# Closing order of a DeepFM kernel: the last six units written out by hand, with more spare matmuls

## The chip, the cores and the metric

The kernel runs on one core of a Trainium2 chip. The metric is the time on the device in microseconds (us) for one execution, as the median of several.

## The reference, cut to what matters

Each of 2048 samples has 26 categorical fields. Row `idx[b, f]` of field f holds two embeddings of 16 numbers (one for the FM part, one for the dense part) and one linear weight.

```python
f_ix = jnp.arange(F)[None, :]
linear_term = fm_bias + lin_w[f_ix, idx].sum(axis=1)
e = fm_emb[f_ix, idx]                       # 2048 x 26 x 16
s = e.sum(axis=1)
fm_out = linear_term + 0.5 * ((s * s).sum(axis=-1) - (e * e).sum(axis=(1, 2)))
d = dnn_emb[f_ix, idx].reshape(B, F * E)
h = jax.nn.relu(d @ W1 + b1)                # 416 -> 64
h = jax.nn.relu(h @ W2 + b2)                # 64 -> 32
dnn_out = (h @ W3 + b3)[:, 0]
return jax.nn.sigmoid((jnp.stack([fm_out, dnn_out], axis=1) @ Wf + bf)[:, 0])
```

## The kernel before, in words

The three tables of a field lie side by side in one table of rows (`in_rows`, 33 numbers each). Four fields are fetched for every sample ("direct"). Of the other 22 fields most indices are at or above the tables' last row, and such a sample takes that last row by a matmul; the few that don't are collected by a preamble on DVE and PE (up to about 60 us) into 45 columns of 128 rows ("pool"). A column serves samples of one or two *halves*; a half is 256 samples, there are eight (0 to 7). A pair (column, half) is a *visit*.

GpSimd (POOL in the profile) issues one indirect DMA after another (`fetch`, L427): 128 rows each, in the order of the list `FETCHES`. Its last ten are the columns 40 to 44, one fetch of tile 14, three of tile 15, and the last field of tile 15 (`last_field`).

The work behind the fetches is cut into N = 37 *units*, in the order of landing (`UNITS`). The last six are: 31 (visits of columns 40 and 41), 32 (columns 42 and 43), 33 (column 44 alone), 34 (direct fields of tile 14), 35 (three direct fields of tile 15) and 36 (the last field of tile 15). Unit 30 is the direct part of tiles 12 and 13, which closes half 6. All go through these stages:

- DVE, `unit(k)`: waits until the rows have landed, then makes what the transposes need (for visits the spread and the squares, L814 to L820; for direct ones L831 to L836; for unit 36 `square_field`, L842 and L844).
- PE, `turn(k)`: matmuls that bring the rows to their samples and transpose them into the PSUM bank `xt[k % 2]` (L933 for visits, L921 direct, L925 last field). It waits until the copy of unit k - 2 has emptied the bank.
- ACT, `keep(k)`: for direct units first a copy of the rows into `direct_wide` (L1057), for which `turn(k)` waits; then the copy of the bank into `x[k % 2]` (L1067).
- PE, `first(k)`: the product of x with the first layer's weights, added to the half's sums (L976 visits, L960 direct, L968 last field). Where a half opens, two products of the table `left_wide` follow (L946).

When the last unit of a *part* is in (`FINAL`), its closing steps follow. Part 6 (tiles 12 and 13) closes with unit 30, part 7 (tile 14) with unit 34, part 8 (tile 15) with unit 36. The steps: ACT `end_first` (relu into h1, L1072) and DVE `end_fm` (L851, L854), both from the sums; PE `second` (L990); ACT `end_second` (L1078); PE `third` (L998), which needs `end_fm` as well; ACT `end_third` (sigmoid into y, L1086). When all nine parts are in y, SP stores it.

Each engine carries out its instructions in the order in which they are written, and waits on semaphores between them. Up to unit 34 a loop sets that order; PE's reads

```python
for k in range(N - 2):
    turn(k)
    if k:
        first(k - 1)
    if k - 2 in FINAL:
        second(FINAL.index(k - 2))
    if k - 3 in FINAL:
        third(FINAL.index(k - 3))
```

ACT's loop is `keep(k)`, then `end_first` of a part closed by k - 1, `end_second` by k - 2, `end_third` by k - 3; DVE's is `unit(k)`, then `end_fm` of a part closed by k - 2. So part 6 closes while the units 31 to 33 run. Behind the loop the rest is written out, with `stay_busy(n)`: n spare bf16 matmuls of 512 columns into the bank `tables` that nobody reads (L1004).

Of the kernel before, what the change touches and what calls it, by code (L numbers as in the profile page):

```python
# [6 lines left out]
P = 128  # L7
# [10 lines left out]
def deepfm_kernel(nc, r_idx, rows_dram, fm_bias, W1, b1, W2, b2, W3, b3, Wf, bf, out, V, DIRECT):  # L18
# [83 lines left out]
    PARTS = PIECES  # L102
# [3 lines left out]
    FETCHES, UNITS, waiting = [], [], []  # L106
# [15 lines left out]
    N = len(UNITS)  # L122
# [10 lines left out]
    FINAL = []  # L133
# [3 lines left out]
    assert sorted(set(FINAL)) == FINAL and UNITS[N - 3][1] == len(PIECES) - 2  # L137
    assert all(k + 3 <= N - 3 for k in FINAL[:-2])
    assert all(FINAL[h] < OPENS[h + 4] for h in range(NH - 4)) and OPENS[LATE] > LEFT_AT + 1
    AHEAD = 4  # L140

    with ExitStack() as ctx:
# [318 lines left out]
        def _(dve):  # L461
# [404 lines left out]

            for k in range(N - 2):
                if k == EARLY:
                    match_samples(0)
                    match_samples(1)  # L870
                unit(k)
                if k == EARLY + 2:
                    make_ends()
                if k == LEFT_AT:
                    dve.wait_ge(left_zeroed, 1)
                    left = dve.value_load(left_i[0:1, 0:1], min_val=0, max_val=B * S)
                    with dve.If(left > 0):
                        add_left()
                    dve.sem_inc(left_ready, 1)
                if k - 2 in FINAL:  # L880
                    end_fm(FINAL.index(k - 2))
            end_fm(len(PARTS) - 2)
            unit(N - 2)
# [4 lines left out]
        def _(pe):  # L888
# [112 lines left out]

            def stay_busy(n):
                for _ in range(n):
                    nc.tensor.matmul(tables[:], lhsT=ones_b[:], rhs=to_slot[:, 0:512 // P, :].rearrange("p s c -> p (s c)"),  # L1004
                                     start=True, stop=True)

            for k in range(N - 2):
                turn(k)
# [4 lines left out]
                if k - 3 in FINAL:  # L1013
                    third(FINAL.index(k - 3))
            first(N - 3)
            stay_busy(1)
# [4 lines left out]
            turn(N - 2)  # L1021
            stay_busy(1)
            turn(N - 1)
            first(N - 2)
            first(N - 1)
# [6 lines left out]
        def _(act):  # L1032
# [55 lines left out]

            for k in range(N - 2):
                keep(k)  # L1090
# [4 lines left out]
                if k - 3 in FINAL:  # L1095
                    end_third(FINAL.index(k - 3))
            end_first(len(PARTS) - 2)
            end_second(len(PARTS) - 2)
# [43 lines left out]
```

## Time and profile before

| | us |
|---|---|
| median of 3 runs | 148.81 (148.77 to 149.69) |
| the profiled execution | 149.19 |
| its span, from the first to the last instruction | 147.5 |
| POOL's last fetch is issued at | 136.25 |
| the last matmul that is needed starts at | 144.01 |

| engine | busy us | share of the span |
|---|---|---|
| PE, matmul | 81.1 | 55% |
| DVE | 114.0 | 77% |
| ACT | 33.9 | 23% |
| POOL | 103.5 | 70% |

Times in the trace count from the start of the span. The profiled execution took 149.19 us in all, 1.69 us of them outside its span. A line of the timeline gives start, length, engine, line of the program, operation and tiles, and in brackets how long the engine had been idle before and what ended that. On PE one fp32 matmul of the program stands as two in the trace (x2), and the length of a group reaches to the end of its last one, so that the start of the next can lie before that end.

### The profile page before, as it was taken

The page shows a single profiled execution, that of the slowest core. Times are in us where ns is not written, and L with a number is a line of the kernel's source. Part 1 is how long each engine was busy: PE and PEld are TensorE (multiplying, and loading weights), DVE is VectorE, ACT ScalarE, POOL GpSimd, SP SyncE. Part 2 cuts the span into 40 slices and gives each one's busy share as a digit, 9 for nine tenths or more (in the row PEclk, how much of TensorE's full clock was granted, in tenths as well). Part 3 has the DMA queues.
Part 4 walks back from the last instruction along what each step waited for, and adds up shares of the span by engine and source line. Part 5 has one row for each costly group of instructions (what it writes and reads, how often), then busy time and mean ns, then how long its engine had stood idle before and what let it go on. Part 6 is the DMA issues. An engine that isn't in the chain of part 4 may idle for free.

```text
span 147.5 us, 2584 instructions
## 1 busy us (share of the span) xinstructions
PE 81.1 (55%) x455; PEld 55.1 (37%) x455; DVE 114.0 (77%) x423; ACT 33.9 (23%) x75; POOL 103.5 (70%) x120
## 2 busy tenths in 40 slices
PE   0010000003303020799797599899979999569791
PEld 0000000002202010577574476577646767435330
DVE  3699999999999999999993897977949974264320
ACT  3300000000000000223233144354442344224340
POOL 5887777777777777777777777777777777777200
PEclk9999999999999999999999999999999999999998
DMA  3233211111111111111111111111111111111000
GB/s 78 15 54 65 44 15 19 17 14 14 14 13 13 18 15 14 16 18 14 14 16 16 16 18 14 14 16 14 14 14 15 13 17 19 18 14 14 9 0 7
DMA packets 8113, 2.82 MB, mean 19 GB/s; under 512 B 6247, under 2 KB 8071, under 8 KB 8093
## 3 DMA queue, kind: packets, MB, share of 16 engines
q0 software_dynamic: 3392, 1.80, 12.5%
q10 hardware_dynamic: 2928, 0.44, 1.7%
q1 hardware_dynamic: 1773, 0.38, 1.5%
q14 instruction: 16, 0.13, 0.3%
q8 instruction: 4, 0.07, 0.2%
HBM read 2.60 MB, written 0.01 MB: 18 GB/s over the span
## 4 chain that ended last, share of the span: by engine, by line
POOL 64%; issue 22%; PE 7%; DMA 3%; ACT 1%; DVE 1%; POOLq 0%; DVEq 0%
POOL direct L427 36%; POOL pool L427 28%; DMA pool<-in_rows,pool_row 2%; PE sums L976 1%; DMA idx_first<-in_r_idx 1%; PE xt L933 1%; PE end_bank L990 1%; PE end_bank L998 1%; PE xt L921 1%; PE sums L960 1%; PE tables L1004 1%; ACT h L1072 1%; ACT ends L1078 0%; POOLq L445 0%; PE sums L968 0%
## 5 line engine op out<-in xcount | busy, mean ns | idle before, releaser
L427 POOL DMA_INDIRECT direct<-in_rows,direct_row x60 | 58.0, 967 | 19.0 <-issue 18.0
L427 POOL DMA_INDIRECT pool<-in_rows,pool_row x45 | 42.5, 945 | 13.7 <-issue 13.7
L933 PE MATMUL xt<-to_sample,pool 128*114 128x256 f32 x106 | 28.7, 392 | 4.6 <-DVE pool L820 4.6
L1067 ACT COPY x<-xt 114x512 f32<-114x512 f32 (+3 forms) x37 | 19.2, 520 | 40.5 <-PE xt L933 28.1
L976 PE MATMUL sums<-x,w_win 114*82 114x256 f32 x106 | 27.7, 379 | 0.0
L799 DVE TENSOR_SCALAR to_sample<-tables,sample 128x256 f32<-128x256 f32 x53 | 25.2, 476 | 0.0
L933 PEld LDWEIGHTS xt<-to_sample,pool 128*114 128x114 f32 x106 | 17.4, 177 | 12.2 <-issue 6.5
L976 PEld LDWEIGHTS sums<-x,w_win 114*82 114x82 f32 x106 | 15.8, 151 | 5.5
L814 DVE TENSOR_TENSOR pool<-tables,pool 128x192 f32<-128x192 f32 (+1 forms) x27 | 9.5, 351 | 6.4 <-DMA pool<-in_rows,pool_row 2.9
L851 DVE TENSOR_SCALAR fm_line<-sums,fm_scale,fm_shift 18x256 f32<-18x256 f32 (+1 forms) x9 | 4.6, 511 | 12.2 <-PE sums L960 4.2
L1057 ACT COPY direct_wide<-direct 128x128 f32<-128x128 f32 (+2 forms) x9 | 2.6, 286 | 49.5 <-issue 48.9
L654 DVE TENSOR_TENSOR to_slot<-slot_i,tables 128x3072 bf16<-128x3072 uint32 x4 | 13.4, 3347 | 0.0
L921 PE MATMUL xt<-ident,direct_wide 128*114 128x128 f32 x32 | 7.1, 351 | 10.9 <-DVE direct_wide L836 8.2
L797 DVE TENSOR_SCALAR tables<-tables,got_field 128x6 f32<-128x6 f32 x53 | 11.8, 223 | 0.0
L921 PEld LDWEIGHTS xt<-ident,direct_wide 128*114 128x114 f32 x32 | 5.2, 224 | 13.8 <-issue 11.6
L898 PE MATMUL sums<-ones,left_over 128*1 128x1 f32 x2 | 0.2, 164 | 17.9 <-DVE left_over L645 17.9
L903 PE MATMUL xt<-moved,to_slot 128*128 128x48 bf16 x48 | 2.3, 215 | 8.6 <-DVE moved L658 8.6
L898 PEld LDWEIGHTS sums<-ones,left_over 128*1 128x1 f32 x2 | 0.1, 80 | 18.5 <-DVE left_over L645 18.5
L893 PE MATMUL sums<-pooled,later 128*128 128x352 bf16 x1 | 0.5, 453 | 10.6 <-DVE pooled L559 10.6
L1078 ACT ACTIVATE ends<-end_bank,b2c 32x256 f32<-32x256 f32 (+1 forms) x9 | 4.0, 441 | 8.1 <-PE end_bank L990 8.1
L820 DVE TENSOR_REDUCE pool<-squares 128x2 f32<-128x32 f32 (+1 forms) x27 | 5.1, 187 | 0.9
L960 PE MATMUL sums<-x,w_direct 114*82 114x256 f32 (+1 forms) x18 | 5.7, 399 | 0.0
(150 smaller groups left out, 115.8 us busy)
## 6 DMA issues: line engine op xcount, KB each, us to landing
direct<-in_rows SPq DMA_DIRECT2D x288, 0.1 KB
direct<-in_rows ACTq DMA_DIRECT2D x96, 0.1 KB
direct<-in_rows,direct_row POOLq DMA_INDIRECT x60, 2.5
pool<-in_rows,pool_row POOLq DMA_INDIRECT x45, 2.4
w_win<-in_W ACTq DMA_DIRECT2D x17, 24.0 KB
idx<-in_r_idx SPq DMA_DIRECT2D x1, 208.0 KB, 3.3
w_rows<-in_W SPq DMA_DIRECT2D x1, 88.0 KB
single_at<-single_byte SPq DMA_DIRECT2D x3, 0.5 KB, 2.6
```

The source lines that it names most:

```text
L427: nc.gpsimd.indirect_dma_start(out=rows, out_offset=None, in_=rows_dram, in_offset=bass.IndirectOffsetOnAxis(ap=numbers, axis=0)).then_inc ...
L654: nc.vector.tensor_tensor(to_slot[:, mine, :], slot_i[:, mine].unsqueeze(2).broadcast_to([P, SLOTS, P]), sample_no[:, 0:P].unsqueeze(1).br ...
L797: step(nc.vector.tensor_scalar(field_is[m % AHEAD][:, j, :], sample_no[:, 0:WIN], float(low(c, h)), got_field[:, c:c + 1], ALU.add, ALU.is ...
L799: ins = nc.vector.tensor_scalar(to_sample[:, m % AHEAD, j, :], sample_no, float(SPAN * h), sample[:, c:c + 1], ALU.add, ALU.is_equal)
L814: nc.vector.tensor_tensor(pool[:, slots, X_SPREAD].rearrange("p c (w e) -> p c w e", e=E), field_is[m % AHEAD][:, 0:n, :].unsqueeze(3).bro ...
L820: nc.vector.tensor_reduce(pool[:, slots, X_SQ], squares[m % 2][:, 0:n], AX.X, ALU.add).then_inc(squares_made, 1)
L851: step(nc.vector.tensor_scalar(fm_line[terms, at], sums(h, terms, t, n), fm_scale[terms, 1:2], fm_shift[terms, 0:1], ALU.mult, ALU.add))
L921: last = nc.tensor.matmul(xt[k % 2][0:D_ROWS, j * P:(j + 1) * P], lhsT=direct_wide[:, t + j, :], rhs=ident[:], start=True, stop=True)
L933: last = nc.tensor.matmul(xt[k % 2][0:X_ROWS, j * SPAN:(j + 1) * SPAN], lhsT=pool[:, v, TURN], rhs=to_sample[:, m % AHEAD, j, :], start=Tr ...
L960: last = nc.tensor.matmul(sums(h, all_rows, t, tiles), lhsT=w1_direct[:], rhs=x[k % 2][0:D_ROWS, 0:tiles * P], start=k == OPENS[h], stop=h ...
L976: last = nc.tensor.matmul(sums(h, all_rows, HT * h, HT), lhsT=w1_win[:, LOWS.index(low(c, h)), :], rhs=x[k % 2][0:X_ROWS, j * SPAN:(j + 1) ...
L1067: nc.scalar.copy(x[k % 2][0:rows, 0:width], xt[k % 2][0:rows, 0:width]).then_inc(x_kept, 1)
```

## The change

The loops of PE, ACT and DVE now end ahead of unit 31 (`NEAR = N - 6`), and what follows is written out (`BEYOND` is part 6). On PE the product of unit 30 comes ahead of the transposes of unit 31; part 6's `second` and `third` come close behind; the transposes of the units 32 and 33 stand side by side, then their products, then the transposes of unit 34. In the last part `first(35)` comes ahead of `turn(36)`. On ACT `end_first(6)` is ahead of `keep(31)`, `end_second(6)` and `end_third(6)` are both ahead of `keep(32)`. On DVE `end_fm(6)` is ahead of `unit(32)`. `stay_busy` can now write to an `xt` bank, after a wait until the bank is empty. Five spare matmuls are added: two ahead of `turn(31)`, one ahead of `turn(32)`, one ahead of `first(34)`, one between `turn(36)` and `first(36)`.

```diff
@@ DVE
-            for k in range(N - 2):
+            for k in range(NEAR):
...
+            unit(NEAR)
+            end_fm(BEYOND)
+            unit(NEAR + 1)
+            unit(NEAR + 2)
+            unit(N - 3)
             end_fm(len(PARTS) - 2)
             unit(N - 2)
             square_field()
@@ PE
-            def stay_busy(n):
+            def stay_busy(n, where=tables):
                 for _ in range(n):
-                    nc.tensor.matmul(tables[:], lhsT=ones_b[:], rhs=to_slot[:, 0:512 // P, :].rearrange("p s c -> p (s c)"),
+                    nc.tensor.matmul(where[:], lhsT=ones_b[:], rhs=to_slot[:, 0:512 // P, :].rearrange("p s c -> p (s c)"),
                                      start=True, stop=True)
 
-            for k in range(N - 2):
+            for k in range(NEAR):
                 turn(k)
                 if k:
                     first(k - 1)
...
+            first(NEAR - 1)
+            pe.wait_ge(x_kept, NEAR - 1)
+            stay_busy(2, xt[NEAR % 2])
+            turn(NEAR)
+            second(BEYOND)
+            first(NEAR)
+            third(BEYOND)
+            pe.wait_ge(x_kept, NEAR)
+            stay_busy(1, xt[(NEAR + 1) % 2])
+            turn(NEAR + 1)
+            turn(NEAR + 2)
+            first(NEAR + 1)
+            first(NEAR + 2)
+            turn(N - 3)
+            stay_busy(1)
             first(N - 3)
             stay_busy(1)
             second(len(PARTS) - 2)
@@ PE
             stay_busy(2)
             turn(N - 2)
             stay_busy(1)
+            first(N - 2)
             turn(N - 1)
-            first(N - 2)
+            stay_busy(1)
             first(N - 1)
@@ ACT
-            for k in range(N - 2):
+            for k in range(NEAR):
...
+            end_first(BEYOND)
+            keep(NEAR)
+            end_second(BEYOND)
+            end_third(BEYOND)
+            keep(NEAR + 1)
+            keep(NEAR + 2)
+            keep(N - 3)
             end_first(len(PARTS) - 2)
```

Three places show it in the built program. The first is PE, from the transposes of unit 31 to the product of unit 34; `sums2` is the bank of half 6, `sums3` that of half 7, `xt1` and `xt0` are the banks of the transposes. Before:

```order
L933 MATMUL xt1<-to_sample,pool 114x256 x2
L960 MATMUL sums2<-x0,w1_direct 82x256
L933 MATMUL xt0<-to_sample,pool 114x256 x2
L976 MATMUL sums3<-x1,w1_win 82x256 x2
L990 MATMUL end_bank<-h1,w2 32x256
L933 MATMUL xt1<-to_sample,pool 114x256
L976 MATMUL sums3<-x0,w1_win 82x256 x2
L998 MATMUL end_bank<-out_weights,ends 128x1 x2
L921 MATMUL xt0<-ident,direct_wide 114x128
L976 MATMUL sums3<-x1,w1_win 82x256
L960 MATMUL sums3<-x0,w1_direct 82x128
```

The same stretch of PE in the changed kernel, as far as the transpose of unit 34:

```order
L971 MATMUL sums2<-x0,w1_direct 82x256
L1015 MATMUL xt1<-to_slot,ones_b 128x512 x2
L944 MATMUL xt1<-to_sample,pool 114x256 x2
L1001 MATMUL end_bank<-h1,w2 32x256
L987 MATMUL sums3<-x1,w1_win 82x256 x2
L1009 MATMUL end_bank<-out_weights,ends 128x1 x2
L1015 MATMUL xt0<-to_slot,ones_b 128x512
L944 MATMUL xt0<-to_sample,pool 114x256 x2
L944 MATMUL xt1<-to_sample,pool 114x256
L987 MATMUL sums3<-x0,w1_win 82x256 x2
L987 MATMUL sums3<-x1,w1_win 82x256
L932 MATMUL xt0<-ident,direct_wide 114x128
```

The product into `sums2` and the closing steps in `end_bank` moved up, the transposes of unit 32 moved behind them, and both products into `sums3` now stand ahead of unit 34's transpose.

The second place is PE's end, the units 35 and 36 (`last_field` is the source of unit 36). Before:

```order
L1004 MATMUL tables<-to_slot,ones_b 128x512 x2
L921 MATMUL xt1<-ident,direct_wide 114x128
L1004 MATMUL tables<-to_slot,ones_b 128x512
L925 MATMUL xt0<-ident,last_field 34x128
L960 MATMUL sums3<-x1,w1_direct 82x128
L968 MATMUL sums3<-x0,w1_field 82x128
```

The same end of PE in the changed kernel:

```order
L1015 MATMUL tables<-to_slot,ones_b 128x512 x2
L932 MATMUL xt1<-ident,direct_wide 114x128
L1015 MATMUL tables<-to_slot,ones_b 128x512
L971 MATMUL sums3<-x1,w1_direct 82x128
L936 MATMUL xt0<-ident,last_field 34x128
L1015 MATMUL tables<-to_slot,ones_b 128x512
L979 MATMUL sums3<-x0,w1_field 82x128
```

The product of unit 35 changed places with the transpose of unit 36, and one spare matmul stands between that transpose and its product.

The third place is ACT, from the copy of unit 31 to that of unit 34 (`h1`, `ends` and `y` are the outputs of the three closing steps of part 6). Before:

```order
L1067 COPY x1<-xt1 114x512
L1072 ACTIVATE h1<-sums2,b1c 64x256
L1067 COPY x0<-xt0 114x512
L1078 ACTIVATE ends<-end_bank,b2c 32x256
L1067 COPY x1<-xt1 114x512
L1086 ACTIVATE y<-end_bank,const_c 128x2
L1057 COPY direct_wide<-direct 128x64
L1067 COPY x0<-xt0 114x128
```

The same stretch of ACT in the changed kernel:

```order
L1099 ACTIVATE h1<-sums2,b1c 64x256
L1094 COPY x1<-xt1 114x512
L1105 ACTIVATE ends<-end_bank,b2c 32x256
L1113 ACTIVATE y<-end_bank,const_c 128x2
L1094 COPY x0<-xt0 114x512
L1094 COPY x1<-xt1 114x512
L1084 COPY direct_wide<-direct 128x64
L1094 COPY x0<-xt0 114x128
```

The step that writes `y` no longer stands between the copy of unit 33 and the copy into `direct_wide` for unit 34.

## Rows read from the trace of the kernel before

**Rows 1.** The page: the chain that ended last, share of the span by engine

```profile
POOL 64%; issue 22%; PE 7%; DMA 3%; ACT 1%; DVE 1%; POOLq 0%; DVEq 0%
```

**Rows 2.** The chain in order of time: start, us, what

```profile
128.76 2.38 DMA pool<-in_rows,pool_row
```

**Rows 3.** Timeline, the last fetch on POOL

```profile
136.25 0.94 POOL L427 DMA_INDIRECT last_field<-in_rows,direct_row  x1 [0.31 <-issue]
```

**Rows 4.** Timeline from 128.7 to 138.6, PE, ACT and one row of DVE

```profile
128.71 0.60 PE L946 MATMUL sums<-ident,left_wide 128*82 128x128 f32 x4
...
129.89 1.09 PE L933 MATMUL xt<-to_sample,pool 128*114 128x256 f32 x4 [0.58 <-DVE pool L820]
...
130.82 0.60 PE L960 MATMUL sums<-x,w_direct 114*82 114x256 f32 x2
131.02 0.59 ACT L1067 COPY x<-xt 114x512 f32<-114x512 f32 x1 [2.60 <-PE xt L933]
...
131.33 0.36 DVE L814 TENSOR_TENSOR pool<-tables,pool 128x192 f32<-128x192 f32 x1 [1.17 <-DMA pool<-in_rows,pool_row]
...
132.26 1.09 PE L933 MATMUL xt<-to_sample,pool 128*114 128x256 f32 x4 [0.84 <-DVE pool L820]
...
134.15 0.62 PE L990 MATMUL end_bank<-h,w 64*32 64x256 f32 x2
...
134.69 0.69 PE L933 MATMUL xt<-to_sample,pool 128*114 128x256 f32 x2
...
135.22 1.03 PE L976 MATMUL sums<-x,w_win 114*82 114x256 f32 x4
...
136.18 0.60 PE L998 MATMUL end_bank<-out_weights,ends 50*128 50x1 f32 x4
...
136.82 0.26 ACT L1086 ACTIVATE y<-end_bank,const_c 128x2 f32<-128x2 f32 x1 [0.81 <-PE end_bank L998]
136.98 0.24 ACT L1057 COPY direct_wide<-direct 128x64 f32<-128x64 f32 x1
...
137.31 0.45 PE L921 MATMUL xt<-ident,direct_wide 128*114 128x128 f32 x2 [0.53 <-issue]
...
138.11 0.45 PE L960 MATMUL sums<-x,w_direct 114*82 114x128 f32 x2
```

**Rows 5.** Timeline from 140.2 to 142.6, PE and ACT

```profile
140.24 0.61 PE L1004 MATMUL tables<-to_slot,ones_b 128*128 128x512 bf16 x2
140.34 0.26 ACT L1086 ACTIVATE y<-end_bank,const_c 128x1 f32<-128x1 f32 x1 [0.53 <-PE end_bank L998]
140.50 0.22 ACT L1057 COPY direct_wide<-direct 128x48 f32<-128x48 f32 x1
...
140.82 0.45 PE L921 MATMUL xt<-ident,direct_wide 128*114 128x128 f32 x2
...
141.11 0.38 PE L1004 MATMUL tables<-to_slot,ones_b 128*128 128x512 bf16 x1
141.31 0.27 ACT L1067 COPY x<-xt 114x128 f32<-114x128 f32 x1 [0.58 <-PE xt L921]
...
141.42 0.41 PE L925 MATMUL xt<-ident,last_field 128*34 128x128 f32 x2
...
141.75 0.45 PE L960 MATMUL sums<-x,w_direct 114*82 114x128 f32 x2
141.86 0.26 ACT L1067 COPY x<-xt 34x128 f32<-34x128 f32 x1 [0.29 <-PE xt L925]
...
142.17 0.44 PE L968 MATMUL sums<-x,w_field 34*82 34x128 f32 x2
```

**Rows 6.** Windows: stretch, length, busy us of PE, PEld, DVE, ACT, POOL; granted PE clock; DMA share, GB/s

```profile
124.00:127.00 3.00, 1.83 (x8) 1.07 (x8) 0.68 (x3) 1.10 (x3) 2.39 (x3) 1.00 0.18 25
...
140.80:144.80 4.00, 3.21 (x16) 1.50 (x15) 0.69 (x2) 1.51 (x5) 0.00 (x0) 1.00 0.00 0
144.80:147.50 2.70, 0.00 (x0) 0.00 (x0) 0.00 (x0) 0.00 (x0) 0.00 (x0) 0.72 0.06 9
```

More of the change, by code:

```diff
@@ L137, in deepfm_kernel @@
     assert sorted(set(FINAL)) == FINAL and UNITS[N - 3][1] == len(PIECES) - 2
-    assert all(k + 3 <= N - 3 for k in FINAL[:-2])
+    NEAR = N - 6
+    BEYOND = len(PARTS) - 3
+    assert FINAL[BEYOND] == NEAR - 1 and all(k + 3 < NEAR for k in FINAL[:BEYOND])
+    assert all(UNITS[k][0] == "visits" for k in range(NEAR, NEAR + 3))
     assert all(FINAL[h] < OPENS[h + 4] for h in range(NH - 4)) and OPENS[LATE] > LEFT_AT + 1
```

## The prediction

> **What bounds the kernel now.** I read the page's chain first. By engine it is POOL's issuing and the pauses between its issues for most of the span, and only the rest is work on PE, ACT and DVE [rows 1]. The change touches nothing that POOL waits for, so all fetches are issued when they were. What can move is what lies behind the last fetches. The last is issued at 136.25 [rows 3]; the chain gives 2.38 us from the start of such a fetch to its landing [rows 2], so the last rows are there at about 138.6 (an estimate from the two). The span ends at 147.5, hence there is slack in the tail that a better order might take.
>
> Next the timeline, in order of time. Up to 132.26 PE waits for rows: both transposes of visits begin after idle time that DVE's squares end [rows 4], and DVE itself waited for the landing. From 132.26 on this reverses. PE goes without a pause through transposes, product, `second` at 134.15, transpose at 134.69, products at 135.22, `third` at 136.18 [rows 4]. Then ACT: the sigmoid of part 6 at 136.82, and behind it in ACT's order the copy into `direct_wide` at 136.98, for which unit 34's transpose at 137.31 waits; PE is idle 0.53 us there. Unit 34's product starts at 138.11. Behind it comes a fixed ladder: relu, `second`, relu, `third`, sigmoid, copy into `direct_wide` at 140.50, unit 35's transpose at 140.82 [rows 5]. Every rung waits for the one before, so this ladder moves as a block with the product of unit 34. Unit 36's product follows at 142.17, and behind it a second ladder down to the store, which the change leaves alone.
>
> So two numbers decide: when unit 34's transpose starts (A, 137.31 now), and how long it is from unit 35's transpose to unit 36's product (B, 142.17 - 140.82 = 1.35 now).
>
> **Durations on PE, start to start** [rows 4, 5]. Four passes of a full visit unit's transposes 129.89 to 130.82 = 0.93; the transpose of a single visit 134.69 to 135.22 = 0.53, which I also use for the 256-column products of units 30 and 33; a full product 135.22 to 136.18 = 0.96; `second` of 256 samples 134.15 to 134.69 = 0.54. `third` of two tiles is 0.60 long to its end; I take 0.53, since the last matmul's end overlaps the next start by about as much everywhere. Two spare matmuls end 0.61 after their start, one 0.38, so a further one takes 0.23. From a transpose's start to ACT's copy: 129.89 to 131.02 = 1.13, and the copy takes 0.59. From the end of an ACT operation to PE's start I take 0.05.
>
> **A, by hand in the new order.** Unit 29's extra products begin at 128.71; four passes of 128 columns are about half of 0.93, so PE is free at about 129.15 (0.44; an estimate from that row). Unit 30's copy was long done: ACT's idle time before 131.02 is 2.60, so it had ended by 128.42 [rows 4]. The product of unit 30 now runs 129.15 to 129.68 instead of from 130.82. The two spares take PE to 130.14. Unit 31's transposes could start at 129.89, and so lose 0.25: 130.14 to 131.07. ACT's copy: 131.27 to 131.86. `second` of part 6 goes 131.07 to 131.61, in PE's gap; its relu on ACT, no longer than the 0.59 of a wider copy, starts at about 129.8 and is done by 130.4. The product of unit 31 waits for the copy: 131.91 to 132.87. `third`: to 133.40. The spare: to 133.63. Only here come unit 32's transposes, which before started at 132.26, so they are 1.37 late: 133.63 to 134.56; unit 33's to 135.09. ACT copies unit 32 from 134.76 to 135.35 and unit 33 to 135.94. Product of unit 32: 135.40 to 136.36; of unit 33, to 136.88. The copy into `direct_wide` follows ACT's copy of unit 33 and is ready at about 136.2, no sigmoid being ahead of it now. Unit 34's transpose: 136.88, against 137.31. A moves by -0.43.
>
> What was won by taking the sigmoid off this path (0.53 of idle, and the wait for `third`) is mostly eaten by two products that now stand ahead of the transpose where one did, by three spares (0.69), and by the gap for the copy of unit 31, in which PE does only `second`.
>
> DVE: `end_fm` of part 6 moves ahead of unit 32. DVE sat idle 1.17 before 131.33 for the landing [rows 4], so it fits about there; unit 33's squares come earlier, which nobody needs. I cost it at nothing; if it did not fit, unit 32's transposes, held by PE to 133.63, would still cover more than 1 us of lateness. The spare ahead of unit 34's product stands in the 0.8 us in which ACT copies: nothing.
>
> **B, in the new order.** Counted from unit 35's transpose: ACT's copy 0.49 to 0.76 (141.31 and its 0.27), the product of unit 35 at 0.81, unit 36's transpose behind it at 1.10 (a pair of 128-column passes holds PE 0.29, from 140.82 to the spare at 141.11), ACT's copy 0.44 later (141.42 to 141.86) and 0.26 long, to 1.80, the product of unit 36 at 1.85 [rows 5]. Before it was 1.35: B moves by +0.50. The reason: before, unit 36's transpose ran while ACT copied unit 35, and its copy overlapped the product of unit 35; now PE holds the transpose until that product is through. It has nothing to wait for, its rows having landed at about 138.6. The spare behind it lies beside ACT's copy and costs nothing.
>
> **Sum.** -0.43 + 0.50 = +0.07 us. Against the profiled execution's own 149.19 that is 149.26; that execution is 0.38 above the median, and against the median it is 148.88. I forecast 148.9, no change that can be measured: 1% is 1.5 us, and about what a measurement of this kernel can tell from none.
>
> **Bounds.** The spares are the term no row shows in this place. A further one costs 0.23 by the pair [rows 5]; if one between fp32 matmuls costs its whole length of 0.38, the three on the path add 0.45 and A is +0.02. If they hid wholly, A would be -1.12, but only where PE would have waited anyway; with the copy of unit 31 in the path a more likely low end is one of three hidden, -0.66. If unit 29's extra products hold PE to their end at 129.31, A is 0.16 later. B: at least 0.29 (the product's place alone), at most 0.66 (0.21 of waiting for the copy, and the product's full length of 0.45). Both ends: -0.66 + 0.29 = -0.37, and +0.02 + 0.16 + 0.66 = +0.84; from the median 148.4 to 149.7.
>
> The Trainium skill's page "TensorE: Matmul & The Clock Gate", section "Back-to-back issue gap", puts a 512-column bf16 matmul in a real stream at about 131 ns. By that figure, an estimate, the three spares would cost 0.39 and not 0.69, and the sum would be -0.23 in place of +0.07; the pair in the rows, 0.23 for one more, speaks against it, and I go by the pair.
>
> **Rivals.** *Only the head counts* (148.4): A moves by -0.43 and B by nothing, if PE's order in the tail doesn't hold what it seems to. For it: PE is idle in short pauses there. Against it: ACT copied unit 36 directly behind its transpose at 141.86, and the product followed at 142.17; nothing else was later [rows 5]. 10%.
>
> *Spares at their full length* (149.3): +0.07 + 0.45. For it: they change data type and weights twice. Against: the pair. 15%.
>
> *The end follows the landing* (faster, 146.6): if the ladder of part 7 no longer stood ahead of unit 36, its transpose could start near 139.2 (landing at 138.6 and about 0.6 for DVE's squares) in place of 141.42, up to 2.2 less. Against: ACT's copy into `direct_wide` still stands behind part 7's sigmoid [rows 5], and the change leaves that. 5%.
>
> *PE falls to its lower clock in the tail* (slower, 150.9). The chain from 136.9 on has ten needed steps on PE: three transposes, three products, two `second`, two `third`. A pair of 128-column passes holds PE 0.29; at 1.2 in place of 2.4 GHz each would be up to that much longer, some 0.2 for the streaming alone: +2.0. It decides from six or seven of the ten steps on. For it: the granted clock did fall, to a mean of 0.72, in the 2.7 us without any matmul at the end. Against it: it stayed at 1.00 from 124 to 127, where PE was busy only 1.83 of 3.00 us, and at 1.00 in the tail at 3.21 of 4.00 [rows 6]; the change adds work to PE there. 4%.
>
> The same page of the Trainium skill, in its Part 1, holds that an array idle for long enough is put back to half rate; by that rule too added spares can only protect. The trace's 1.00 through a thin stretch agrees, and leaves them nothing to give back.
>
> **Chances.** Forecast 66%, the others 10, 15, 5 and 4. Faster by over 1%: 0.05; within 1%: 0.91; slower by over 1%: 0.04. The range from the bounds, the upper one cut a little since it adds three worst cases: 148.4 to 149.5.
>
> **What the profile of the changed kernel would show.** Unit 30's product at about 129.2; unit 31's transposes at 130.1; unit 32's at 133.6, without idle time before them; unit 34's at 136.9 without a pause for ACT; unit 35's at 140.4; unit 36's at 141.5, behind unit 35's product, and its own product at 142.2 to 142.3, as before. Last sigmoid at about 144.5. I am wrong if unit 34's transpose moves by more than 0.7, if unit 36's product starts less than 1.6 or more than 2.0 behind unit 35's transpose, or if the granted clock in the tail isn't 1.00.

## The result, and the profile after

| us | before | changed |
|---|---|---|
| median of 8 runs each | 149.09 (148.66 to 149.69) | 147.94 (147.58 to 148.38) |
| profiled execution | 149.19 | 148.22 |
| its span | 147.5 | 146.5 |

The ratio is 0.992, with a 95% interval of 0.9892 to 0.9947. The forecast was 148.9 with a range of 148.4 to 149.5: too slow, and the measured time lies below the range. The move is under the 1% that I called measurable, but its interval excludes no change, so the forecast of nothing measurable failed as well.

First where it went. The chain of the page, by engine, hardly differs from [rows 1]:

```profile
POOL 62%; issue 21%; PE 9%; DMA 3%; ACT 2%; DVE 1%; POOLq 0%; DVEq 0%
```

The timeline of the changed kernel, the lines that answer to [rows 3] and [rows 4] (POOL's last fetch, then PE and ACT up to unit 34's product):

```profile
129.22 0.60 PE L971 MATMUL sums<-x,w_direct 114*82 114x256 f32 x2
129.87 0.38 PE L1015 MATMUL xt<-to_slot,ones_b 128*128 128x512 bf16 x1
130.09 1.02 PE L944 MATMUL xt<-to_sample,pool 128*114 128x256 f32 x4
...
131.79 1.09 PE L987 MATMUL sums<-x,w_win 114*82 114x256 f32 x4
132.81 0.60 PE L1009 MATMUL end_bank<-out_weights,ends 50*128 50x1 f32 x4
133.35 0.39 PE L1015 MATMUL xt<-to_slot,ones_b 128*128 128x512 bf16 x1
133.57 1.46 PE L944 MATMUL xt<-to_sample,pool 128*114 128x256 f32 x6
135.27 1.52 PE L987 MATMUL sums<-x,w_win 114*82 114x256 f32 x6 [0.24 <-ACT x L1094]
136.63 0.38 PE L932 MATMUL xt<-ident,direct_wide 128*114 128x128 f32 x2
...
137.37 0.45 PE L971 MATMUL sums<-x,w_direct 114*82 114x128 f32 x2
```

and from the timelines of ACT and POOL:

```profile
135.60 0.26 ACT L1084 COPY direct_wide<-direct 128x64 f32<-128x64 f32 x1
...
136.31 0.94 POOL L433 DMA_INDIRECT last_field<-in_rows,direct_row  x1 [0.30 <-issue]
```

The transposes of unit 31 at 130.09 and of unit 32 at 133.57 stand where the prediction put them (130.14, 133.63). Unit 34's starts at 136.63 and not at 136.88: the three products ahead of it took 1.36 together (135.27 to 136.63), where I had added 0.96 and 0.52.

The end, which answers to [rows 5]:

```profile
140.09 0.45 PE L932 MATMUL xt<-ident,direct_wide 128*114 128x128 f32 x2
140.37 0.38 PE L1015 MATMUL tables<-to_slot,ones_b 128*128 128x512 bf16 x1
140.89 0.45 PE L971 MATMUL sums<-x,w_direct 114*82 114x128 f32 x2
141.26 0.41 PE L936 MATMUL xt<-ident,last_field 128*34 128x128 f32 x2
141.60 0.39 PE L1015 MATMUL tables<-to_slot,ones_b 128*128 128x512 bf16 x1
142.02 0.44 PE L979 MATMUL sums<-x,w_field 34*82 34x128 f32 x2
```

From unit 35's transpose to unit 36's product it is 142.02 - 140.09 = 1.93 (predicted 1.85, before 1.35). So the two terms pull against each other as forecast. The last sigmoid, before and changed:

```profile
144.40 0.26 ACT L1086 ACTIVATE y<-end_bank,const_c 128x1 f32<-128x1 f32 x1 [0.53 <-PE end_bank L998]
```

```profile
144.25 0.26 ACT L1113 ACTIVATE y<-end_bank,const_c 128x1 f32<-128x1 f32 x1 [0.53 <-PE end_bank L1009]
```

That is 0.15 us, or 0.21 when both are counted from the start of POOL's last fetch (7.94 against 8.15 us).

A second trace of each kernel (e11_before_again, e12_after_again) shows how firm that is. In the kernel before it is 8.15 again. In the changed kernel it is 8.24: POOL's last fetch starts 0.55 earlier than in the first trace (135.76), but the last sigmoid only 0.25 (144.00), and unit 34's transpose stands 0.63 behind that fetch and not 0.32. The difference is there at unit 30's transposes already. First trace, then second:

```profile
127.42 0.66 PE L932 MATMUL xt<-ident,direct_wide 128*114 128x128 f32 x4 [1.52 <-DVE direct_wide L842]
```

```profile
127.18 0.66 PE L932 MATMUL xt<-ident,direct_wide 128*114 128x128 f32 x4
136.39 0.38 PE L932 MATMUL xt<-ident,direct_wide 128*114 128x128 f32 x2
```

In the first PE had been idle for 1.52 us until the rows came, in the second it came to them straight from earlier work. The kernel before waits for rows once more at unit 32 (132.26), and falls back into step with POOL there; the changed one doesn't wait again. So on PE and ACT the change is worth between 0.21 earlier and 0.09 later, no gain that both traces show.

The span, however, shrank by 1.0. The rest lies behind the last sigmoid, in the store of 8 KB. In the view of DMA issues the last number is the time from issue to landing; here the changed kernel:

```profile
out<-y SPq DMA_DIRECT2D x1, 8.0 KB, 1.5
```

and the kernel before, in a second trace of it (e11_before_again; the first gave 2.3):

```profile
out<-y SPq DMA_DIRECT2D x1, 8.0 KB, 2.6
```

Neither PE's order nor ACT's touches this store. What does is seen in windows of the second trace of the kernel before (columns as in [rows 6]; the last is what the DMA engines moved, in GB/s):

```profile
142.70:143.95 1.25, 1.00 (x4) 0.23 (x3) 0.68 (x2) 0.71 (x2) 0.00 (x0) 1.00 0.00 0
144.75:146.30 1.55, 0.00 (x0) 0.00 (x0) 0.00 (x0) 0.00 (x0) 0.00 (x0) 0.58 0.12 16
```

and of a second trace of the changed kernel (e12_after_again):

```profile
142.70:143.95 1.25, 1.03 (x5) 0.50 (x5) 0.28 (x1) 0.36 (x1) 0.00 (x0) 1.00 0.06 13
144.75:146.30 1.55, 0.00 (x0) 0.00 (x0) 0.00 (x0) 0.00 (x0) 0.00 (x0) 0.52 0.06 5
```

5 GB/s over 1.55 us are the 8 KB of the store. 16 GB/s over 1.55 us are 25 KB: the store and 16 KB more. In the changed kernel those 16 KB were moved before, between 142.70 and 143.95 (13 GB/s over 1.25 us). They are a packet of the queue that the page calls `q8 instruction: 4, 0.07`, four packets of 16 KB, program code. The trace's packet records, which no view lists one by one, give their starts: before, the fourth starts at 144.90, 0.21 behind the store's issue, and takes 0.88; fifteen of the store's sixteen semaphore increments land by 146.13, the sixteenth at 146.96. In the changed kernel it starts at 142.96, and all sixteen are there by 145.99.

The same records show the link between the two. Of the store's 144 small packets nine are left over in e11_before_again: the others have all started by 145.80, the nine start from 146.18 on, and the code packet ends at 146.20. In e6_pad1 below, which has the widest gap, the others have started by 145.32 and the nine start from 146.09 on, where the code packet ends at 146.10. In all six traces with a slow store the sixteenth increment lands 1.17 to 1.18 us behind the end of the code packet. So a sixteenth of the store waits for that packet; that both sit on one DMA engine is the reading of this, the records don't name the engine.

The Trainium skill's page "Runtime: NRT & Kernel Launch", section "Instruction fetch mechanics", says that each engine's sequencer has its code brought by its own DMA queue in blocks of 16 KiB (256 instructions), in sequence, and that a taken branch to outside the held window forces a fetch of its own. The four packets of 16 KB agree. That this queue is PE's is inferred from e1_pad5 below, where only PE's stream is longer and its packets move. When the fourth is fetched is what the runs below ask.

### The profile page after: what moved, and what is told of

The parts are those of the page before. It is cut to its first block, busy times and chain, and to the rows that moved or that the text cites. A ratio compares the mean times of both kernels' runs of the same rounds, so it can differ in the third digit from the quotient of the medians.

```text
span 146.5 us, 2592 instructions
## 1 busy us (share of the span) xinstructions
PE 81.9 (56%) x458; PEld 55.6 (38%) x460; DVE 113.9 (78%) x423; ACT 33.9 (23%) x75; POOL 103.5 (71%) x120
## 4 chain that ended last, share of the span: by engine, by line
POOL 62%; issue 21%; PE 9%; DMA 3%; ACT 2%; DVE 1%; POOLq 0%; DVEq 0%
POOL direct L433 36%; POOL pool L433 26%; PE sums L987 2%; DMA direct<-in_rows,direct_row 2%; DMA idx_first<-in_r_idx 1%; PE xt L944 1%; ACT x L1094 1%; PE sums L971 1%; PE xt L932 1%; PE end_bank L1009 1%; PE tables L1015 1%; PE end_bank L1001 1%; ACT h L1099 1%; ACT ends L1105 1%; PE xt L1015 0%
```

## The experiments

"Code fetch" is the theory that the gain is mostly the store, which a 16 KB code fetch no longer meets; "schedule" is the rival that the order of the tail made it. Positions are counted from the start of POOL's last fetch, since that start itself moved between 135.70 and 136.49 from run to run. For the kernel before this evens the traces out: the last sigmoid lies 8.09 to 8.19 behind it in its two traces and in e1, e6 and e10, whose tails are the same. For the new head it does so only in part, since PE's leftover work can reach into it: the two traces of the changed kernel differ by 0.30. Times of different batches are compared with care: a ratio is taken against the kernel before of the same batch.

**e1_pad5.** Nothing but the length of PE's stream: five matmuls where PE is idle in the preamble.

```diff
@@ the kernel before, PE
             pe.wait_ge(later_made, 2)
+            for _ in range(5):
+                nc.tensor.matmul(xt[0][:, 0:P], lhsT=ones_b[:], rhs=later[:], start=True, stop=True)
             pe.wait_ge(pooled_made, 1)
```

> The kernel before with nothing changed in its tail: five 128-column matmuls are added where PE idles early on, so PE's instruction stream is as much longer as by the five spares of the change. Theory 'code fetch' (a 16 KB fetch of PE's instructions holds one DMA engine while the result is stored; ten more instructions bring it forward past that moment): last sigmoid unmoved at 144.4, the 16 KB fetch about 1.5 us earlier, the store 1.5 us to landing in place of 2.3, median 148.2 to 148.4 against 149.1. Rival 'schedule' (the order of the tail made the gain): the same as before, 149.0 to 149.2, store 2.3.

Measured: 147.98 against 148.84 in the same batch, ratio 0.9958 (0.9935 to 0.9981). In its trace the code fetch starts at 140.79, 3.15 ahead of the last sigmoid, and the store takes 1.45. The tail is as before: last sigmoid 8.11 behind POOL's last fetch (8.15). I had expected the fetch 1.5 us earlier and a median of 148.2 to 148.4; it came 4.1 earlier in the trace. So without any change of order the kernel gains a good part of what the whole change gained: 0.6 of 1.2 us by the ratios, 0.86 of 1.15 by the medians. That the store itself was what got shorter is seen in SP's waits, here of e1_pad5:

```profile
SPq L142 <- DMA out<-y: 1.1, 1, 1.1
```

and of the kernel before in its second trace:

```profile
SPq L142 <- DMA out<-y: 2.3, 1, 2.3
```

**e2_no_spares.** The change without its five spares.

```diff
@@ the changed kernel, PE
-            pe.wait_ge(x_kept, NEAR - 1)
-            stay_busy(2, xt[NEAR % 2])
...
-            pe.wait_ge(x_kept, NEAR)
-            stay_busy(1, xt[(NEAR + 1) % 2])
...
             turn(N - 3)
-            stay_busy(1)
...
             turn(N - 1)
-            stay_busy(1)
```

> The changed kernel without its five added spare matmuls (the order alone). Theory 'code fetch': unit 34's transpose 0.5 to 0.7 earlier than in the changed kernel (136.0 to 136.1), last sigmoid 143.6 to 143.8, but the fetch falls back on the store, which takes 2.2 to 2.4 to landing: about 148.1. Rival 'schedule': all of the spares' time is won, store 1.5, about 147.3. Rival 'clock' (the spares keep PE at its higher clock): granted clock in the tail under 1.00 and the last sigmoid later than 144.25.

Measured: 148.55 (147.39 to 149.03), ratio 0.9963 (0.993 to 0.9996), where I had said about 148.1. By the median it is slower than the changed kernel (of another batch, and the intervals overlap a little), though its last sigmoid comes earlier, 7.64 against 7.94 and 8.24 behind POOL's last fetch. Its code fetch starts at 143.91, 0.43 behind the last sigmoid, and the store takes 2.46:

```profile
out<-y SPq DMA_DIRECT2D x1, 8.0 KB, 2.5
```

The order alone, without spares, is in these traces worth 0.51 us on PE and ACT (8.15 - 7.64), and with the store as slow as before the time fell by 0.29 (medians) to 0.55 (ratio). The granted clock stayed at 1.00 up to 141 and was 0.95 in the last 3 us; the lengths of its last matmuls (0.40 and 0.35) are those of the changed kernel, so the clock didn't cost it anything yet.

**e3_old_tail.** The change, with unit 36's transpose ahead of unit 35's product again.

```diff
@@ the changed kernel, PE
-            first(N - 2)
             turn(N - 1)
             stay_busy(1)
+            first(N - 2)
             first(N - 1)
```

> The changed kernel with the tail's old order: the transpose of unit 36 ahead of the product of unit 35, all spares kept, so as many PE instructions. My step B: unit 35's transpose to unit 36's product 1.35 to 1.5 in place of 1.93, last sigmoid 0.45 to 0.6 earlier than 144.25. Theory 'code fetch': the fetch still comes well before the store, so the time falls by as much, to 147.3 to 147.5. Rival (the product ahead of the transpose is what pays): slower than the changed kernel, 148.2 or more.

Measured: 147.25 (147.14 to 147.85), ratio 0.9913 (0.9878 to 0.9949). These are its lines:

```profile
139.58 0.45 PE L932 MATMUL xt<-ident,direct_wide 128*114 128x128 f32 x2
139.86 0.38 PE L1015 MATMUL tables<-to_slot,ones_b 128*128 128x512 bf16 x1
140.17 0.41 PE L936 MATMUL xt<-ident,last_field 128*34 128x128 f32 x2
140.51 0.39 PE L1015 MATMUL tables<-to_slot,ones_b 128*128 128x512 bf16 x1
140.73 0.38 PE L971 MATMUL sums<-x,w_direct 114*82 114x128 f32 x2
141.05 0.44 PE L979 MATMUL sums<-x,w_field 34*82 34x128 f32 x2
```

1.47 from unit 35's transpose to unit 36's product, in place of 1.93 in both traces of the changed kernel: the tail's new order does cost what step B said, 0.46 with the spare left in. The last sigmoid is 7.57 behind POOL's last fetch (7.94 and 8.24). I had said 0.45 to 0.6 and 147.3 to 147.5. The time is 0.7 lower than the changed kernel's 147.94, but that is another batch; by the ratios the two differ by 0.1 us, and the intervals overlap. The 0.46 is shown on PE's rows, not by the times.

**e4_lean_pad5** and **e5_lean.** Head in the new order, tail in the old, no added spares; e4 has the five early matmuls, e5 hasn't. Their tails are the same code. This is what e5 leaves out of e4:

```diff
@@ e5_lean against e4_lean_pad5, PE
-            for _ in range(5):
-                nc.tensor.matmul(xt[0][:, 0:P], lhsT=ones_b[:], rhs=later[:], start=True, stop=True)
```

> Head in the new order without added spares, tail in the old order, and five matmuls in PE's idle time early on in their place. If all three terms add (spares 0.6, tail order 0.5, fetch ahead of the store 0.8): last sigmoid 143.0 to 143.3, store 1.5, median 146.7 to 147.0. If the fetch's place goes by time rather than by the count of instructions: store 2.3, 147.5 or more.

> e4_lean_pad5 without the five early matmuls: the tail is the same, PE's instruction stream ten shorter. Theory 'code fetch': last sigmoid as there (7.05 us behind the start of POOL's last fetch), the 16 KB fetch 3 to 4 us later and with the store, whose last increment comes 2.3 to 2.5 us after its issue in place of 1.46: median 147.6 to 147.8 against 146.82. Rival (early matmuls help in another way, or nothing hangs on them): 146.8.

Measured: 146.82 (five of six runs 146.72 to 146.84, one 147.41), ratio 0.9877 (0.9837 to 0.9918), and 147.66 (146.93 to 148.59), ratio 0.9903 (0.9873 to 0.9934). The last sigmoid lies 7.05 and 7.00 behind POOL's last fetch, so the schedule is the same; the store takes 1.46 and 2.21. The code fetch is at 140.03 in e4, as the windows of both show (e4, then e5):

```profile
139.90:141.00 1.10, 1.10 (x7) 0.55 (x6) 0.00 (x0) 0.30 (x2) 0.00 (x0) 1.00 0.05 15
143.20:144.60 1.40, 0.00 (x0) 0.00 (x0) 0.00 (x0) 0.00 (x0) 0.00 (x0) 1.00 0.07 6
```

```profile
139.90:141.00 1.10, 1.10 (x7) 0.59 (x7) 0.00 (x0) 0.31 (x2) 0.00 (x0) 1.00 0.00 0
143.90:145.30 1.40, 0.00 (x0) 0.00 (x0) 0.00 (x0) 0.00 (x0) 0.00 (x0) 1.00 0.11 18
```

In e5 no code moves between 139.9 and 141, and 18 GB/s over 1.40 us (25 KB) move with the store. This pair is the cleanest test: same tail, ten instructions more, and a store 0.75 us shorter. The medians differ by 0.84, but they are of two batches; by the ratios it is 0.4, and the intervals overlap. Median and store of e4 came as expected if all three terms add. Its last sigmoid, at 142.77, is 0.2 below the 143.0 to 143.3 that I had said, with POOL's last fetch 0.6 earlier than in the changed kernel's first trace.

**e6_pad1** and **e10_pad3.** The kernel before with one and with three early matmuls; the edit is e1's with another number.

> The kernel before with one early matmul in place of five (two instructions more). Theory 'code fetch by the count of instructions': the fetch starts at 7.6 to 8.5 us behind POOL's last fetch in place of 8.65, and may end with the store's packets or just ahead of them: store 1.5 to 2.3, median 148.2 to 148.9. Rival 'schedule': 148.8 to 149.1 as before. If it is already as quick as with five, a step of two instructions is enough.

> The kernel before with three early matmuls (six instructions). With one, the 16 KB fetch came 9.2 behind POOL's last, with five at 5.0. Theory 'a step': from some number on PE's stream itself reaches into the fourth piece before its end, and the fetch is early (store 1.46, 147.9 to 148.1); below it the piece is fetched when PE jumps to the program's end (store 2.2 to 3.0, 148.6 to 149). Three tells on which side the step lies. Rival 'in proportion': fetch at about 7, store 1.5.

Measured: 148.68 (147.86 to 149.51), ratio 0.997 (0.9941 to 0.9998), and 148.36 (147.73 to 150.28), ratio 0.9956 (0.9928 to 0.9983). With one, the fetch starts at 145.00, 9.23 behind POOL's last fetch, and the store takes 3.03; I had expected it a little earlier than in the kernel before and was wrong. With three it is at 140.79, 4.48 behind POOL's last fetch, even a bit ahead of e1's 4.96, and the store takes 1.45. So it is a step, not a proportion, and it lies between two and six instructions. The times don't show it: the medians lean the same way, but the intervals overlap, and e10 missed the 147.9 to 148.1 that I had said. Its runs had an outlier at 150.28, and its profiled one a late start of POOL's last fetch (136.31).

**e8_none.** e5_lean without any spares, the seven of the kernel before included.

```diff
@@ e8_none against e5_lean, PE
             first(N - 3)
-            stay_busy(1)
             second(len(PARTS) - 2)
-            stay_busy(1)
             third(len(PARTS) - 2)
-            stay_busy(2)
             turn(N - 2)
-            stay_busy(1)
             turn(N - 1)
             first(N - 2)
             first(N - 1)
-            stay_busy(1)
             second(len(PARTS) - 1)
-            stay_busy(1)
             third(len(PARTS) - 1)
```

> e5_lean without any spare matmuls, the seven of the kernel before left out too: PE's stream is 14 instructions shorter than e5_lean's. Theory 'clock' (spares hold PE at 2.4 GHz): the granted clock falls in the tail, PE's 128-column pairs take up to 0.6 in place of 0.45, and the last sigmoid is over 0.5 us later. Theory 'not needed': granted clock 1.00 until the last product, last sigmoid 7.0 to 7.1 behind POOL's last fetch. Theory 'code fetch': the last 16 KB fetch comes after the store's packets or not at all, so the store takes 1.46, and the median is 146.8 to 147.0; if it still falls on the store, 147.6.

Measured: 148.4 (147.47 to 148.98), ratio 0.9955 (0.9925 to 0.9984). Against e5 of the same batch that is 0.74 more. Its code fetch starts at 143.93, 0.24 behind the last sigmoid, although its stream is 14 instructions shorter than e5's, where it is 0.44 behind. So with a stream that doesn't reach the step the fetch goes with PE's end, not with a count: it starts 0.28 us behind the end of PE's last matmul here, 0.47 to 0.54 in four other traces, 1.07 in e6. And the granted clock fell:

```profile
138.00:141.00 3.00, 1.92 (x10) 1.17 (x10) 0.77 (x5) 1.26 (x5) 0.00 (x0) 0.90 0.00 0
141.00:143.00 2.00, 1.11 (x4) 0.29 (x3) 0.69 (x2) 0.72 (x2) 0.00 (x0) 0.50 0.00 0
```

```profile
140.77 0.71 PE L979 MATMUL sums<-x,w_field 34*82 34x128 f32 x2
141.93 0.63 PE L1001 MATMUL end_bank<-h,w 64*32 64x128 f32 x2 [0.45 <-ACT h L1087]
143.11 0.55 PE L1009 MATMUL end_bank<-out_weights,ends 50*128 50x1 f32 x2 [0.54 <-ACT ends L1093]
```

0.50 is the lower level, 1.2 GHz. The pairs are 0.71, 0.63 and 0.55 long in place of 0.44, 0.40 and 0.35, the last sigmoid is 7.75 behind POOL's last fetch in place of 7.00, and PE's work before the fall had been 2.19 of 3.00 us and then 1.92 of 3.00. The Trainium skill's page "TensorE: Matmul & The Clock Gate", Part 1, has an idle array fall back to half rate. The level agrees, 0.50 here; but PE was not idle in this case, only thinly used.

**e7_ladder_pad6** and **e9_ladder2.** Attempts to beat both kernels: unit 35's rows land about 1.5 us before PE turns to them, because part 7's closing steps stand in front. Both have six early matmuls. First e7:

```diff
@@ e7_ladder_pad6 against e4_lean_pad5, PE
             second(len(PARTS) - 2)
             stay_busy(1)
+            turn(N - 2)
             third(len(PARTS) - 2)
-            stay_busy(2)
-            turn(N - 2)
             stay_busy(1)
             turn(N - 1)
@@ ACT
             end_second(len(PARTS) - 2)
+            keep(N - 2)
             end_third(len(PARTS) - 2)
-            keep(N - 2)
             keep(N - 1)
```

> A version that should beat both: e4_lean_pad5's head; in the tail part 7's third and sigmoid no longer stand ahead of unit 35 (PE: second, turn(35), third, turn(36), first(35), first(36); ACT: keep(35) ahead of end_third), six early matmuls. Theory (the ladder of part 7 holds up unit 35, whose rows landed long before): last sigmoid 0.7 to 1.1 us earlier than 7.05 behind POOL's last fetch, store 1.46, median 145.8 to 146.2. Rival (the landing or DVE's squares hold unit 36 anyway): under 0.3 us gained, 146.5 or more.

Measured: 147.1 (146.96 to 147.2), ratio 0.9879 (0.9839 to 0.9918). It failed: unit 36's product is 4.87 behind POOL's last fetch, as against 4.83 in e4. DVE made unit 35's sums only from 138.25, behind `end_fm` of part 7, and unit 35's transpose waited until 138.96. Part of it is no fault of this order: unit 34's transpose was 0.41 behind POOL's last fetch, against 0.03 in e4 with the same head, since earlier work kept PE from unit 30's transposes until 127.62 here, against 127.09 there. The granted clock, too, fell to a mean of 0.67 between 141 and 144, probably because the move had taken two spares out. e9 changes both, with nine spares in the place of e7's five:

```diff
@@ e9_ladder2 against e7_ladder_pad6, PE
             turn(N - 3)
+            stay_busy(1)
             first(N - 3)
-            stay_busy(1)
+            stay_busy(2)
             second(len(PARTS) - 2)
-            stay_busy(1)
             turn(N - 2)
-            third(len(PARTS) - 2)
-            stay_busy(1)
+            stay_busy(2)
             turn(N - 1)
             first(N - 2)
+            third(len(PARTS) - 2)
             first(N - 1)
-            stay_busy(1)
+            stay_busy(2)
             second(len(PARTS) - 1)
-            stay_busy(1)
+            stay_busy(2)
             third(len(PARTS) - 1)
@@ ACT (put: the copy into direct_wide, taken out of keep)
+            put(N - 2)
             end_second(len(PARTS) - 2)
             keep(N - 2)
-            end_third(len(PARTS) - 2)
             keep(N - 1)
+            end_third(len(PARTS) - 2)
@@ DVE
+            unit(N - 2)
             end_fm(len(PARTS) - 2)
-            unit(N - 2)
             square_field()
```

> e7_ladder_pad6 with what its trace showed to be in the way taken out: on DVE unit 35's sums stand ahead of end_fm of part 7 (there they waited until 138.25 for it), on ACT the copy into direct_wide stands ahead of end_second, on PE the transposes of units 35 and 36 both stand ahead of part 7's third, and five more spares fill the waits, since the granted clock fell there. Theory (order on DVE and ACT, not the landing, held unit 36): unit 36's product 0.8 to 1.2 us earlier than 4.87 behind POOL's last fetch, granted clock 1.00, last sigmoid 6.0 to 6.3 behind it, median 145.8 to 146.2. Rival (landing and squares): product at 4.6 or more, 146.6 or more.

```profile
138.94 0.38 PE L938 MATMUL xt<-ident,last_field 128*34 128x128 f32 x2 [0.24 <-DVE last_field L850]
139.25 0.45 PE L973 MATMUL sums<-x,w_direct 114*82 114x128 f32 x2
139.62 0.38 PE L1011 MATMUL end_bank<-out_weights,ends 50*128 50x1 f32 x2
139.87 0.42 PE L981 MATMUL sums<-x,w_field 34*82 34x128 f32 x2
```

Unit 36's transpose now waits for DVE's squares of the last rows. DVE starts them at 138.41, close behind both the landing (138.27) and its own `end_fm` of part 7 (138.38). The product comes 4.04 behind POOL's last fetch (139.87 - 135.83), 0.83 earlier than in e7; 0.42 of that lies ahead of unit 34's transpose (at -0.01 here), so the cleaner figure is the 0.79 against e4. Last sigmoid 6.26 behind, store 1.46, granted clock 1.00 up to 141. The profiled execution took 146.06. The median of six runs is 146.66 (146.06, 146.07, 146.64, 146.68, 148.01, 148.06), ratio 0.9886 (0.9834 to 0.9938), over the 145.8 to 146.2 that I had said. It beats the kernel before and the changed one by its median, as e4 does; which of e4 and e9 is better the six runs don't tell, and the two at 148 I have no trace of.

**e11_before_again** and **e12_after_again**: unchanged copies, for second traces.

> The kernel before once more, for a second trace of it. Theory 'code fetch': a 16 KB fetch starts within 1 us of the last sigmoid, and one increment of the store's semaphore comes 0.6 us or more behind the other fifteen. If the fetch were somewhere else, the slow store would have another cause.

> The changed kernel once more, for a second trace of it: 16 KB fetch 1 to 2 us ahead of the last sigmoid, the sixteen increments of the store within 0.3 us, store 1.4 to 1.5.

Measured: 149.6 and 147.97, one run each. Fetch and store came as expected in both. What I had not expected is e12's last sigmoid, 8.24 behind POOL's last fetch, told above.

Together, fetch and store in all fourteen traces (us; "fetch" is the start of the last 16 KB code packet against the last sigmoid's start, "store" from issue to the last increment):

| kernel | fetch | store |
|---|---|---|
| before; again | +0.50; +0.44 | 2.27; 2.65 |
| e5_lean | +0.44 | 2.21 |
| e2_no_spares | +0.43 | 2.46 |
| e8_none | +0.24 | 2.10 |
| e6_pad1 | +1.04 | 3.03 |
| changed; again | -1.29; -1.29 | 1.46; 1.45 |
| e3_old_tail | -1.40 | 1.46 |
| e4_lean_pad5 | -2.74 | 1.46 |
| e1_pad5; e10_pad3 | -3.15; -3.61 | 1.45; 1.45 |
| e7_ladder_pad6; e9_ladder2 | -3.25; -3.49 | 1.46; 1.46 |

No trace is an exception: a fetch that starts after the last sigmoid costs the store 0.65 to 1.6 us, one that starts over a microsecond ahead of it costs nothing. Why the code is fetched at PE's end where its stream doesn't reach the fourth block by itself was not tried on its own. The rule on taken branches of the Trainium skill's page "Runtime: NRT & Kernel Launch", section "Instruction fetch mechanics", would explain it if PE's stream ended in a jump; e8 fits that, but no run or trace here shows such a jump.

## Why the prediction was wrong

The step that failed is a sentence ahead of the sum: "a second ladder down to the store, which the change leaves alone". The ladder stayed as it was (2.23 from unit 36's product to the last sigmoid in both kernels), but the store behind it did not: 0.82 us of the 0.97 between the two profiled executions are there, and I had taken everything behind the last sigmoid as fixed. What the runs showed in its place: a 16 KB code packet that fell on the store in the kernel before and lengthened it to 2.27 us, and that the ten added instructions brought forward, so that the store took 1.46. None of my rivals moved the store either, and none of my three signs of being wrong could tell it: they all look at PE. Two held (1.93, and the clock at 1.00); unit 34's transpose moved by 0.74 and 0.43 in the two pairs of traces, on both sides of the 0.7 that I had set. The bounds were made of PE's terms alone, and so the range ended at 148.4.

- *A, unit 34's transpose, -0.43.* Measured 1.07 behind POOL's last fetch before and 0.32 after: -0.74; in the second pair of traces 1.06 and 0.63: -0.43, as forecast. The mechanism was right, down to unit 32's transposes at 133.57 without idle time. The mis-sized term, in both traces, is the row of products: 1.36 for six passes and not 1.48, since equal matmuls in a row follow each other more closely than the start of another kind does, from which the 0.96 and 0.52 were taken. That is 0.12; another 0.12 in the first trace is that unit 32's transposes stand that much earlier from POOL's last fetch than in the sum, and the rest the copy behind them. In the second they stand 0.19 later, behind PE's leftover work, which the sum didn't have, and the two errors cancel: that the -0.43 comes out there is luck.
- *The three spares, 0.69.* By e2 they cost the head 0.30 (unit 34's transpose 0.02 behind POOL's last fetch without them, 0.32 with them), or 0.60 against the second trace: unit 31's transposes would have waited for their rows in part of their time. The sum had that in it: of the 0.69 it charged the path 0.25 and 0.23. The choice of 0.23 each over the full 0.38 was right (133.35 to 133.57 is 0.22).
- *B, +0.50.* Measured +0.58, and e3 took 0.46 of it back, the rest being the added spare. This step stood.
- *The sum without the store*, that is the way to the last sigmoid, measured -0.21 and +0.09 in the two pairs of traces, against +0.07. This part of the forecast is not refuted.
- *Rivals.* "PE falls to its lower clock" did not happen in the changed kernel (1.00 up to its last matmul), but e8 shows that the mechanism is real here and near: without any spares it costs 0.75 us. "The end follows the landing" was rightly kept small for this change; e9 shows that a tail close to the landing needs the order of all three engines. "Spares at their full length" was wrong by the rows, "only the head counts" by e3.
- *The spares' real use* escaped me. In the changed kernel they buy no time by the clock over the seven already there (e2's last matmuls are as short), but as ten instructions they move a code fetch out of the store's way.

## What to carry to other kernels

Read the time from the last compute instruction to the end of the span in both traces, and split the landing of the last DMA by its semaphore increments: a single increment that comes late can be another transfer in its way, and a code packet of 16 KB is one. Take a second trace of both kernels before believing 0.2 us of a tail: here it was 0.30 off. Where the last code packet comes near the end of the kernel, a few harmless instructions early on are worth trying alone, as a control for every change that adds or removes instructions. In a serial tail look at every engine's order before moving a step on one of them, and refill with spares what a shorter tail loses of the clock.

## What the runs showed of the hardware

- A code packet of 16 KB that is under way when the store of 8 KB is issued, or starts in the 0.75 us behind it, holds up a sixteenth of the store: the last increment lands 1.17 to 1.18 us behind the packet's end in six traces, and the store takes 2.10 to 3.03 us in place of 1.45.
- The fourth 16 KB of code starts at PE's end or 3 to 4 us before, with no value between in the kernel before with one, three or five more matmuls; one more made it later (9.23 against 8.65 behind POOL's last fetch). The earlier three packets moved as well, the first from 65.98 to 52.12 with one more matmul. How the position follows from the length is open.
- The start varies: POOL's third fetch holds it 2.16 us in the changed kernel's first trace and 1.62 in the second, and everything behind is shifted by as much up to POOL's last fetch (136.31 and 135.76). The runs of the changed kernel lie in two groups, at 147.6 and 148.2 to 148.4. Whether this makes them is open: between the two traces the span differs by only 0.24.

```profile
6.37 2.16 POOL L433 DMA_INDIRECT direct<-in_rows,direct_row  x1 [0.30 <-issue]
```

```profile
6.36 1.62 POOL L433 DMA_INDIRECT direct<-in_rows,direct_row  x1 [0.30 <-issue]
```
